# Routing expert slots by token number and gathering their rows, with fp16 bias products and a sum buffer per tile

## The chip, the cores and the metric

The kernel runs on one core of a Trainium2 chip. The metric is the device time of one execution in microseconds, taken as the median of several executions.

## The reference

One decoder layer in fp32: 16 sequences of 100 tokens, width 512. Causal self-attention and cross-attention over 722 context rows come first (16 heads each); then a mixture of eight experts, of which each token takes the two with the largest gates. The part that the change touches:

```python
x = x + attn(layernorm(x), ...)              # causal, rotary, 16 heads
x = x + xattn(layernorm(x), ctx_768, ...)    # 722 context rows, 16 heads
def ffn(x, gate_w, gate_b, expert_w, expert_b):      # x: (16, 100, 512), E = 8
    gates = softmax(einsum('bsh,eh->bse', x, gate_w) + gate_b)
    top_gates, top_idx = top_k(gates, 2)
    expert_out = einsum('bsh,eoh->bseo', x, expert_w) + expert_b
    selected = take_along_axis(expert_out, top_idx[..., None], axis=2)
    return (selected * top_gates[..., None]).sum(axis=2)
x = x + ffn(layernorm(x), ...)
```

## The kernel before

The two attentions are pipelined over the 16 sequences; each engine walks the same list of steps, and small "chunks" of other work fill TensorE between the cross-attention's steps, through four filler PSUM banks. A matmul of high precision is three fp16 products of high and low halves (`split3`). The tokens of the first 14 sequences (11 tiles) are normed, gated and sorted by expert: their rows are stored to DRAM, loaded again, and scattered by GpSimd, twice each, into a zeroed scratch of 29 tiles of 128 slots, so that every tile belongs to one expert. During the last sequence the expert weights are transposed as filler (FW). Then comes the slot stage (ST transposes a slot tile, SM multiplies it by its expert's weights), in which each tile is loaded into a ring of four and its result stored. Last, the two late tiles (sequences 15 and 16) go densely through all eight experts, 16 products, while each early tile's two result rows per token are gathered and added to its residual and its bias product (gates times expert biases, in fp32) in a ring of four sum buffers.

Of the kernel before, what the change touches and what calls it, by code (L numbers as in the profile page):

```python
# [87 lines left out]
CHUNK_KINDS = ("CX", "CK", "CV", "SS", "SP", "MX", "PV", "BV", "FX", "FG", "FW", "FL", "FR", "ST")  # L88
# [26 lines left out]
def moved(steps, name, to):  # L115
# [9 lines left out]
    ["T0a", "exp0a", "PV3", "FW11", "PL"],  # L125
# [5 lines left out]
    ["T1b", "exp1b", "high1a", "PV0", "FW33", "FW40"],  # L131
    ["A2", "max_A2", "low1a", "high1b", "TP", "FW41"],
    ["B2", "max_B2", "low1b", "FW42", "FW43"],
    ["MX2", "SC5", "FW50", "FW51"],
    ["T2a", "exp2a", "FS11", "SC6", "FW52", "FW53"],
    ["T2b", "exp2b", "high2a", "PV1", "FN11", "FW60", "FW61"],
    ["A3", "max_A3", "low2a", "high2b", "FW62", "FW63"],
    ["B3", "max_B3", "low2b", "FX11", "FW70"],
    ["MX3", "SC7", "FL11", "FW71"],
    ["T3a", "exp3a", "SC8", "FW72", "FW73"],  # L140
    ["T3b", "exp3b", "high3a", "PV2", "high3b", "SC9", "SC10"],
]
END_EXTRA = {2: ["PV3", "scale_heads"], 5: ["TT"], 6: ["TP"], 9: ["FS12"], 10: ["FN12"], 11: ["FX12"], 12: ["FL12"],
             13: ["RT10", "RE1"], 14: ["RT11"], 15: ["RT12"], 16: ["RT13"]}
END_STEPS = [["low3a", "low3b", "ST0", "ST1"]] + [
    ([f"ST{j + 2}"] if j + 2 < SLOT_TILES else []) + [f"SM{j}"] + END_EXTRA.get(j + 1, []) for j in range(SLOT_TILES)]

# [20 lines left out]
FFN_KINDS = ("FS", "FN", "FX", "FL", "FG", "FW", "FR", "RT", "RE", "RP", "PL", "SC", "ST", "SM", "BV")  # L168
# [43 lines left out]
def build_layer(nc, x, ctx, sWq, sbq, sWk, sbk, sWv, sbv, sWo, sbo, cWq, cbq, cWkv, cbkv, cWp, cbp,  # L212
                gW, gb, eW, eb, rope, x2_dram, out):
    with ExitStack() as stack:
# [126 lines left out]
        y_again = [y_kept[:, (t + 3) % 4] for t in range(EARLY)]  # L341
# [12 lines left out]
        part_sum, part = ring32["sum"], (ring32["first"], ring32["second"])  # L354
        slotsT = [cv_all[0][:, i * KD * 2 * P:(i + 1) * KD * 2 * P].rearrange("p (s k t) -> p s k t", s=2, k=KD)
                  for i in range(3)]
        route_all = sb("route_all", [P, 5 * TILES * E])
# [20 lines left out]
        gT_tok = after_probs[0:E, 0:TILES * P].rearrange("e (t p) -> e t p", t=TILES)  # L378
        e_bias = after_probs[0:E, TILES * P:TILES * P + D]
# [4 lines left out]
        again_loaded = [sem(f"again_loaded{i}") for i in range(4)]  # L384
# [3 lines left out]
        tokT_ready, tokT_out, eb_ready, eb_out = (sem(n) for n in ("tokT_ready", "tokT_out", "eb_ready", "eb_out"))  # L388
        y_done, bias_out = sem("y_done"), sem("bias_out")
# [85 lines left out]
        def ffn_sync(sp):  # L475
            for t in range(EARLY):
                if t >= 4:
                    store_sum(sp, t - 4)
                    sp.wait_ge(sum_stored[t % 4], 16 * (t // 4))
                sp.dma_start(part_sum[0:tile_rows(t)[1], t % 4], x2_rows(t)).then_inc(sum_loaded[t], 16)  # L480
            for t in range(EARLY - 4, EARLY):
                store_sum(sp, t)
            for t in range(EARLY, TILES):
                at, n = tile_rows(t)
                sp.wait_ge(bias_out, t - EARLY + 1)
                sp.wait_ge(y_done, LATE * (E - 1) + t - EARLY + 1)
                sp.dma_start(out.rearrange("b l d -> (b l) d")[at:at + n], y[t]).then_inc(late_stored, 16)
# [254 lines left out]
        def sync_iteration(sp, it):  # L742
# [28 lines left out]
            if n == B - 2:  # L771
# [4 lines left out]
                for t in range(4):  # L776
                    load_again(sp, t)
# [782 lines left out]
```

## Time and profile before

| what | value |
|---|---|
| median of 3 runs | 1278.73 us (1278.46 to 1280.29) |
| the profiled execution's own time | 1280.48 us |
| its span in the profile | 1278.7 us |
| PE busy | 1194.4 us (93%) |
| DVE busy | 830.7 us (65%) |
| ACT busy | 642.2 us (50%) |
| POOL busy | 729.6 us (57%) |
| mean granted TensorE clock | 0.975 |
| bytes moved by DMA | 93.28 MB, mean 73 GB/s |

PE is TensorE, DVE VectorE, ACT ScalarE, POOL GpSimd, SP SyncE, which issues most DMAs. Busy shares are averages over the whole span; the change acts in its last fifth. From 1040 us the DMA engines are busy 45 to 60% of the time, where most of the earlier slices show 10 to 20%. L12 is line 12 of the kernel.

### The profile page before, as it was taken

What the parts mean: (1) busy time and instruction counts of PE and PEld (TensorE: products, weight loads), DVE (VectorE), ACT (ScalarE), POOL (GpSimd) and SP (SyncE); (2) the same over time, 40 slices, a digit from 0 to 9 for tenths busy, and PEclk for the clock granted to TensorE, in tenths of its full rate; (3) what the DMA queues carried; (4) which work ended last, traced back from release to release, by engine and by line L of the source; (5) the groups of instructions that cost most, each with busy time, mean ns of one, the idle gap of its engine ahead of it and who ended that gap; (6) DMA issues with size and microseconds to landing.
All of it is one profiled execution on the core that took longest, in us unless ns stands there. A gap on an engine that the chain in (4) does not pass through costs nothing.

```text
span 1278.7 us, 43327 instructions
## 1 busy us (share of the span) xinstructions
PE 1194.4 (93%) x19120; PEld 806.8 (63%) x19120; DVE 830.7 (65%) x1455; ACT 642.2 (50%) x946; POOL 729.6 (57%) x690
## 2 busy tenths in 40 slices
PE   4789899999999999999999999999999877699997
PEld 4456576767667676767676767676767555555543
DVE  4658476858585867676767777677777586423156
ACT  4335556556565656565656464646565535533300
POOL 1436656667676766667675857575757455500042
PEclk9799999999999999999999999999999988799999
DMA  8010611010202010101011110101010345455356
GB/s 302 2 42 2 240 44 50 3 59 3 66 4 65 17 44 9 53 17 52 19 50 32 38 48 12 43 17 52 17 58 11 116 159 190 146 159 170 131 163 212
DMA packets 47840, 93.28 MB, mean 73 GB/s; under 512 B 3775, under 2 KB 15351, under 8 KB 47655
## 3 DMA queue, kind: packets, MB, share of 16 engines
q1 hardware_dynamic: 44135, 79.03, 18.7%
q0 software_dynamic: 3520, 11.47, 2.9%
q8 instruction: 154, 2.52, 0.8%
q14 instruction: 31, 0.25, 0.1%
HBM read 60.13 MB, written 30.36 MB: 71 GB/s over the span
## 4 chain that ended last, share of the span: by engine, by line
PE 86%; DVE 4%; DMA 3%; POOL 3%; ACT 2%; issue 1%; another core or an unknown queue 1%; SPq 1%; ACTq 0%; DVEq 0%
PE psum L323 56%; PE psum L922 7%; PE psum L1025 6%; PE psum L1010 5%; PE psum L940 2%; PE psum L899 2%; PE psum L891 1%; DMA bank<-in_L_attn_Wv 1%; DMA out<-bank 1%; PE psum L967 1%; PE psum L855 1%; PE psum L907 1%; DVE xT L1176 1%; POOL bank L1444 1%
## 5 line engine op out<-in xcount | busy, mean ns | idle before, releaser
L1444 POOL TENSOR_TENSOR bank<-prob,bank 128x1200 f16<-128x1200 f32 x128 | 314.6, 2468 | 188.4 <-ACT bank L1120 188.3
L1268 DVE TENSOR_REDUCE c_most<-psum 100x4 f32<-100x1444 f32 x128 | 211.6, 1653 | 14.7 <-PE psum L1010 12.6
L323 PE MATMUL psum<-bank,cT 128*128 128x512 f16 (+1 forms) x864 | 198.7, 379 | 0.1
L323 PE MATMUL psum<-cT,bank 128*128 128x361 f16 x1152 | 196.1, 321 | 0.0
L1111 ACT ACTIVATE prob<-psum 128x1200 f32<-128x1200 f32 x128 | 150.0, 1172 | 76.6 <-PE psum L1025 62.4
L1176 DVE TENSOR_TENSOR cv<-psum,cv 128x512 f16<-128x512 f32 x125 | 86.0, 688 | 107.4 <-ACT cv L1102 57.2
L1120 ACT ACTIVATE bank<-prob 128x1200 f16<-128x1200 f32 x128 | 151.7, 1198 | 1.4
L323 PEld LDWEIGHTS psum<-cT,bank 128*128 128x128 f16 x1152 | 106.1, 99 | 65.5 <-DVE c_raw L1195 3.0
L323 PEld LDWEIGHTS psum<-bank,cT 128*128 128x128 f16 (+1 forms) x864 | 85.1, 101 | 88.2 <-issue 4.1
L1102 ACT ACTIVATE cv<-psum 128x512 f16<-128x512 f32 x96 | 57.4, 598 | 149.9 <-PE psum L323 148.3
L1229 DVE SCALAR_TENSOR_TENSOR bank<-psum,b_part,bank 128x361 f16<-128x361 f32 x128 | 74.4, 592 | 81.1 <-ACT bank L1088 81.1
L1088 ACT ACTIVATE bank<-psum,b_part 128x361 f16<-128x361 f32 x128 | 72.1, 563 | 105.8 <-PE psum L323 105.8
L323 PE MATMUL psum<-xT,bank 128*128 128x100 f16 x2304 | 114.2, 210 | 10.1 <-DVE xT L1176 7.6
L323 PEld LDWEIGHTS psum<-xT,bank 128*128 128x128 f16 x2304 | 108.4, 99 | 16.6 <-DVE xT L1176 12.7
L922 PE MATMUL psum<-cv,bank 128*128 128x65 f16 (+1 forms) x3072 | 107.4, 195 | 1.8 <-POOL bank L1444 1.8
L922 PEld LDWEIGHTS psum<-cv,bank 128*128 128x128 f16 (+1 forms) x3072 | 103.2, 99 | 5.4 <-issue 2.0
L1025 PE MATMUL psum<-cq,bank 32*128 32x100 f16 x4608 | 87.8, 206 | 11.2 <-ACT prob L1111 5.2
L1010 PE MATMUL psum<-bank,cq 32*100 32x361 f16 x1536 | 85.7, 326 | 6.4 <-DVE c_most L1268 5.8
L1025 PEld LDWEIGHTS psum<-cq,bank 32*128 32x128 f16 x4608 | 67.9, 94 | 36.6 <-issue 15.0
L323 PE MATMUL psum<-bank,xT 128*100 128x512 f16 x384 | 88.8, 381 | 0.0
L323 PE MATMUL psum<-bank,cv 128*128 x348 | 79.5, 379 | 0.5 <-issue 0.5
L1431 POOL TENSOR_TENSOR c_raw<-c_raw,s_rinv 100x400 f32<-100x400 f32 x64 | 54.0, 855 | 41.2 <-DVE s_rinv L1339 41.2
(215 smaller groups left out, 1905.8 us busy)
## 6 DMA issues: line engine op xcount, KB each, us to landing
c_raw<-in_ctx SPq DMA_DIRECT2D x16, 960.0 KB
xs_scratch<-y_kept SPq DMA_DIRECT2D x1, 7424.0 KB, 22.8
c_raw<-xs_scratch SPq DMA_DIRECT2D x29, 256.0 KB, 2.7
ys_scratch<-bank SPq DMA_DIRECT2D x29, 256.0 KB, 2.0
bank<-in_L_ffn_expert_w SPq DMA_DIRECT2D x7, 1024.0 KB, 7.7
x_in<-in_x SPq DMA_DIRECT2D x16, 200.0 KB
x_scratch<-x_out SPq DMA_DIRECT2D x16, 200.0 KB
y_kept<-x_scratch SPq DMA_DIRECT2D x10, 256.0 KB, 3.2
```

The costliest lines, as they stand in the source:

```text
L323: last = pe.matmul(out_ap, a(pa), b(pb), start=(i == 0 and j == 0), stop=(i == len(pairs) - 1 and j == 2))
L922: last = pe.matmul(f[:, c * HV:(c + 1) * HV], prob16[i % 2][0:r, at:at + P], cv[odd][0:r, t, HT * i + c, 0:HV], start=t + p == 0, stop=t + ...
L1010: last = pe.matmul(score[0:L, c, 0:HC], cq[it.odd][rows, a, o], split_k[it.odd][rows, b, o, hf * HC:(hf + 1) * HC], start=i == 0, stop=i == 2)
L1025: last = pe.matmul(score[:, c, j * L:(j + 1) * L], minus[rows] if a is None else split_k[it.odd][rows, b, o, t * CW:(t + 1) * CW], max_spl ...
L1088: op = act.activation(split_k[not it.odd][:, 0, i // 2, (i % 2) * HC:(i % 2 + 1) * HC], f[:, 0:HC], ACT.Identity, bias=b_part[:, 3, i // 2 ...
L1102: op = act.activation(cv_half[not it.odd][0:r, i, :, 0], f[0:r, 0:D].rearrange("k (h d) -> k h d", h=H), ACT.Copy)
L1111: act.activation(prob[:, part].rearrange("k (c q) -> k c q", c=HT), score[:, :, 0:3 * L], ACT.Exp, scale=SOFT)\
L1120: act.activation(prob16[o % 2][:, part * PT:(part + 1) * PT], prob[:, part], ACT.Copy).then_inc(prob_high, 1)
L1176: return dve.tensor_tensor(dst, src, high, ALU.subtract)
L1229: op = dve.scalar_tensor_tensor(k[:, 1, i // 2, c], f[:, 0:HC], b_part[:, 3, i // 2:i // 2 + 1], k[:, 0, i // 2, c], ALU.add, ALU.subtract)
L1268: dve.tensor_reduce(c_most[:, hf], score[0:L, :, 0:HC], AXIS.X, ALU.max).then_inc(max_done, 1)
L1444: pool.tensor_tensor(prob16[o % 2][:, (2 + part) * PT:(3 + part) * PT], prob[:, part], prob16[o % 2][:, part * PT:(part + 1) * PT], ALU.su ...
```

## The change

- GpSimd scatters each token's number (one fp32, from an iota) to its two sorted places, into a scratch of 29 x 128 numbers, where it scattered the token's row of 512 before. The zero fill of the scratch shrinks likewise, and the rows are no longer loaded again before the scatter.
- At the start of the slot stage SyncE loads the numbers as 29 rows, TensorE transposes them (SI), VectorE makes them integers, and GpSimd gathers each slot tile's rows by them (SG), into the same ring of four.
- The bias products take fp16 operands: gates and biases are split into high and low halves, stacked along the contraction (rows 0, 32 and 64 of 72), so that one product holds all three terms. They (BS), and the transposes of the gates ahead of them (GT), are chunks of the slot stage, where they came between the dense products before.
- Each early tile has a sum buffer of its own; residuals are loaded in the slot stage and get their bias there. The dense part of VectorE then only adds the two gathered parts, from the fourth dense product on.
- The residual rows of the last two sequences are written by VectorE straight into the late tiles, without a store and a load. The norm, transpose and gate logits of the first late tile (FS11, FN11, FX11, FL11) move from the last sequence to the slot stage.

```diff
@@ -122,28 +122,32 @@
     ["low3a", "A0", "max_A0", "SC1", "FW00", "FW01"],
     ["B0", "max_B0", "low3b", "FW02", "FW03"],
     ["MX0", "SC2", "FW10"],
-    ["T0a", "exp0a", "PV3", "FW11", "PL"],
+    ["T0a", "exp0a", "PV3", "FW11"],
     ["T0b", "exp0b", "high0a", "FW12", "FW13"],
     ["A1", "max_A1", "low0a", "high0b", "FW20", "FW21"],
     ["B1", "max_B1", "low0b", "scale_heads", "FW22", "FW23"],
     ["MX1", "SC3", "FW30", "FW31"],
     ["T1a", "exp1a", "SC4", "TT", "FW32"],
-    ["T1b", "exp1b", "high1a", "PV0", "FW33", "FW40"],
+    ["T1b", "exp1b", "high1a", "PV0", "SC5", "FW33", "FW40"],
     ["A2", "max_A2", "low1a", "high1b", "TP", "FW41"],
     ["B2", "max_B2", "low1b", "FW42", "FW43"],
-    ["MX2", "SC5", "FW50", "FW51"],
-    ["T2a", "exp2a", "FS11", "SC6", "FW52", "FW53"],
-    ["T2b", "exp2b", "high2a", "PV1", "FN11", "FW60", "FW61"],
+    ["MX2", "SC6", "FW50", "FW51"],
+    ["T2a", "exp2a", "SC7", "GZ", "FW52", "FW53"],
+    ["T2b", "exp2b", "high2a", "PV1", "SC8", "FW60", "FW61"],
     ["A3", "max_A3", "low2a", "high2b", "FW62", "FW63"],
-    ["B3", "max_B3", "low2b", "FX11", "FW70"],
-    ["MX3", "SC7", "FL11", "FW71"],
-    ["T3a", "exp3a", "SC8", "FW72", "FW73"],
-    ["T3b", "exp3b", "high3a", "PV2", "high3b", "SC9", "SC10"],
+    ["B3", "max_B3", "low2b", "FW70"],
+    ["MX3", "SC9", "FW71"],
+    ["T3a", "exp3a", "SC10", "FW72", "FW73"],
+    ["T3b", "exp3b", "high3a", "PV2", "high3b", "PL"],
 ]
-END_EXTRA = {2: ["PV3", "scale_heads"], 5: ["TT"], 6: ["TP"], 9: ["FS12"], 10: ["FN12"], 11: ["FX12"], 12: ["FL12"],
-             13: ["RT10", "RE1"], 14: ["RT11"], 15: ["RT12"], 16: ["RT13"]}
-END_STEPS = [["low3a", "low3b", "ST0", "ST1"]] + [
-    ([f"ST{j + 2}"] if j + 2 < SLOT_TILES else []) + [f"SM{j}"] + END_EXTRA.get(j + 1, []) for j in range(SLOT_TILES)]
+END_EXTRA = {1: ["EB", "G30"], 2: ["PV3", "scale_heads", "FS11"], 3: ["FN11"], 4: ["GT0"], 5: ["TT", "FX11"],
+             6: ["TP", "FS12"], 7: ["GT1", "FN12", "FL11"], 9: ["FX12"],
+             10: ["FL12"], 11: ["RT10", "RE1"], 12: ["RT11"], 13: ["RT12"], 14: ["RT13", "G31"], 16: ["GT2"], 17: ["GT3"],
+             18: ["BS0", "BS1"], 19: ["BS2"], 20: ["BS3", "BS4"], 21: ["BS5"], 22: ["BS6", "BS7"], 23: ["BS8"],
+             24: ["BS9", "BS10"], 25: ["BS11", "BS12"]}
+END_STEPS = [["low3a", "SI", "SG0", "SG1", "SG2", "SG3", "low3b", "ST0", "ST1"]] + [
+    ([f"ST{j + 2}"] if j + 2 < SLOT_TILES else []) + [f"SM{j}"] + ([f"SG{j + 4}"] if j + 4 < SLOT_TILES else []) +
+    END_EXTRA.get(j + 1, []) for j in range(SLOT_TILES)]
...
-        y_again = [y_kept[:, (t + 3) % 4] for t in range(EARLY)]
         raw_e = [(bank[:, (e + 1) * KD * 2 * D:(e + 2) * KD * 2 * D].bitcast(F32) if e < E - 1 else
                   c_flat[:, 0:KD * D]).rearrange("p (o h) -> p o h", o=KD) for e in range(E)]
 
-        xn_dram = nc.dram_tensor("xn_scratch", (EARLY * P, D), F32, kind="Internal").ap()
-        xs_dram = nc.dram_tensor("xs_scratch", (SLOTS, D), F32, kind="Internal").ap()
+        xn_dram = nc.dram_tensor("xn_scratch", (EARLY_ROWS, D), F32, kind="Internal").ap()
+        ids_dram = nc.dram_tensor("ids_scratch", (SLOTS, 1), F32, kind="Internal").ap()
         ys_dram = nc.dram_tensor("ys_scratch", (SLOTS, D), F32, kind="Internal").ap()
         ring32 = {k: v[:, 0:4 * KD * P].rearrange("p (i d) -> p i d", i=4)
                   for k, v in (("slots", c_flat),
-                               ("slots_out", prob16[0].bitcast(F32)), ("sum", prob16[1].bitcast(F32)),
+                               ("slots_out", prob16[0].bitcast(F32)),
                                ("first", cT[:].rearrange("p k s c -> p (k s c)").bitcast(F32)),
...
                                ("second", w_cross["p"].rearrange("p k s f -> p (k s f)").bitcast(F32)))}
         slots, slots_out = ring32["slots"], ring32["slots_out"]
-        part_sum, part = ring32["sum"], (ring32["first"], ring32["second"])
+        part = ring32["first"], ring32["second"]
+        row_sum = ([y_kept[:, i] for i in range(4)] + [cv_all[1].bitcast(F32)[:, i * D:(i + 1) * D] for i in range(6)] +
+                   [prob16[1].bitcast(F32)[:, 0:D]])
+        STACK = 72
+        stack_at = 3 * KD * P
+        stack_space = cv_all[0].bitcast(F32)[:, stack_at:stack_at + TILES * (STACK + E // 2) + D // 2]
+        gates_stack = stack_space[:, 0:TILES * STACK].rearrange("p (t s) -> p t s", t=TILES)
+        gates_high = stack_space[:, TILES * STACK:TILES * (STACK + E // 2)].bitcast(F16)\
...
-        def load_again(sp, t):
-
-            at, n = tile_rows(t)
-            if t >= 4:
-                sp.wait_ge(scattered[t % 4], 32 * (t // 4))
-            sp.dma_start(y_again[t][0:n], xn_dram[at:at + n]).then_inc(again_loaded[t % 4], 16)
-
-        ORDER = ([("slots", j, None) for j in range(SLOT_TILES)] +
-                 [("dense", e, t) for e in range(E) for t in range(EARLY, TILES)])
-        PLACE_CONSTS = 8
-
-        def dense_count(i):
-
-            return sum(o[0] == "dense" for o in ORDER[:i + 1])
-
-        GATES_AT = SLOT_TILES + 1
-        BIAS_FROM = len(ORDER) - TILES
-        BIAS_ORDER = tuple(range(EARLY, TILES)) + tuple(range(EARLY))
-
-        def bias_at(i):
-
-            n = i - BIAS_FROM
-            return n if 0 <= n < TILES else None
+        ORDER = [(e, t) for e in range(E) for t in range(EARLY, TILES)]
+        FIRST_SUM = 3
...
-            sp.dma_start(out.rearrange("b l d -> (b l) d")[at:at + n], part_sum[0:n, t % 4])\
+            sp.dma_start(out.rearrange("b l d -> (b l) d")[at:at + n], row_sum[t][0:n])\
               .then_inc(sum_stored[t % 4], 16)
 
-        def load_slots(sp, j):
-            sp.dma_start(slots[:, j % 4], xs_dram[j * P:(j + 1) * P]).then_inc(slots_loaded[j % 4], 16)
+        def load_sum(sp, t):
+            sp.dma_start(row_sum[t][0:tile_rows(t)[1]], x2_rows(t)).then_inc(sum_loaded[t], 16)
+
+        def store_late(sp, t):
+            at, n = tile_rows(t)
+            sp.dma_start(out.rearrange("b l d -> (b l) d")[at:at + n], y[t]).then_inc(late_stored, 16)
...
         def ffn_tensor(pe):
-            def turn_gates():
-                pe.wait_ge(route, 2 * ROUTED)
-                for i in range(TILES):
-                    if i % 4 == 0 and i >= 8:
-                        pe.wait_ge(tokT_out, i // 4 - 1)
-                    last = pe.transpose(psum[0:E, 6 + i // 4 % 2, (i % 4) * P:(i % 4 + 1) * P], gates[:, i], ident[:])
-                    if i % 4 == 3 or i == TILES - 1:
-                        last.then_inc(tokT_ready, 1)
-
-            def bias(n):
-                t = BIAS_ORDER[n]
-                if n == 0:
-                    pe.wait_ge(tokT_out, (TILES + 3) // 4)
-                    pe.wait_ge(e_bias_loaded, 16)
-                if n >= 2:
-                    pe.wait_ge(bias_out, n - 1)
-                pe.matmul(psum[:, 6 + n % 2, 0:D], gT_tok[:, t], e_bias, start=True, stop=True).then_inc(eb_ready, 1)
-
-            pe.wait_ge(chunk_out, ALL_CHUNKS)
-            for i in range(SLOT_TILES, len(ORDER)):
-                _, e, t = ORDER[i]
-                if ORDER[i - 4][0] == "dense":
-                    pe.wait_ge(y_done, dense_count(i - 4))
+            for i, (e, t) in enumerate(ORDER):
+                if i < 4:
+                    pe.wait_ge(slot_out, SLOT_TILES - 3 + i)
                 else:
-                    pe.wait_ge(slot_out, ORDER[i - 4][1] + 1)
-                split3(pe, psum[0:L, i % 4, 0:D], [(lambda p, k=k: xT3[t][:, p, k], lambda p, k=k: wT_all[:, e, k, p])
-                                                   for k in range(KD)]).then_inc(y_ready, 1)
-                if i == GATES_AT:
-                    turn_gates()
-                if bias_at(i) is not None:
-                    bias(bias_at(i))
+                    pe.wait_ge(y_done, i - 3)
+                split3(pe, psum[0:L, (SLOT_TILES + i) % 4, 0:D],
+                       [(lambda p, k=k: xT3[t][:, p, k], lambda p, k=k: wT_all[:, e, k, p])
+                        for k in range(KD)]).then_inc(y_ready, 1)
...
+        def dve_stack_zero(dve):
+
+            dve.memset(gates_stack, 0.0).then_inc(stack_zeroed, 1)
+            dve.memset(e_bias_raw, 0.0).then_inc(stack_zeroed, 1)
+
+        def dve_stack(dve, part):
+
+            tiles = routed_tiles(part)
+            dve.wait_ge(route, ROUTED * (part + 1))
+            if part == 0:
+                dve.wait_ge(stack_zeroed, 2)
+            dve.tensor_copy(gates_high[:, tiles], gates[:, tiles]).then_inc(stack_high, 1)
+            dve.wait_ge(stack_high, part + 1)
+            for i in range(2):
+                dve.tensor_copy(gates_stack[:, tiles, DH * i:DH * i + E], gates_high[:, tiles]).then_inc(stacked, 1)
+            dve.tensor_tensor(gates_stack[:, tiles, 2 * DH:2 * DH + E], gates[:, tiles], gates_high[:, tiles],
+                              ALU.subtract).then_inc(stacked, 1)
+
+        def dve_bias_split(dve):
+
+            dve.wait_ge(e_bias_loaded, 48)
+            dve.tensor_copy(e_bias, e_bias_raw).then_inc(eb_high, 1)
+            dve.wait_ge(eb_high, 1)
+            low = slice(DH, DH + E)
+            dve.tensor_tensor(e_bias[low], e_bias_raw[low], e_bias[low], ALU.subtract).then_inc(eb_split, 1)
...
         def ffn_vector(dve):
-            def add_part(n, t):
-
-                dve.wait_ge(eb_ready, n + 1)
-                dve.wait_ge(sum_loaded[t], 16)
-                s = part_sum[:, t % 4]
-                dve.tensor_tensor(s, psum[:, 6 + n % 2, 0:D], s, ALU.add).then_inc(bias_out, 1)
-                dve.wait_ge(bias_out, n + 1)
+            def add_parts(t):
+
                 dve.wait_ge(parts_loaded[t], 32)
-                dve.wait_ge(g_part_set, 2)
+                s = row_sum[t]
                 dve.scalar_tensor_tensor(s, part[0][:, t % 4], g_part[:, 0, t:t + 1], s, ALU.mult, ALU.add)\
                    .then_inc(sum_step, 1)
                 dve.wait_ge(sum_step, t + 1)
@@ -666,33 +647,38 @@
                    .then_inc(sum_done, 1)
 
             dve.wait_ge(chunk_out, ALL_CHUNKS)
-            for i in range(SLOT_TILES, len(ORDER)):
-                _, e, t = ORDER[i]
-                dve.wait_ge(y_ready, dense_count(i))
-                if dense_count(i) > LATE:
-                    dve.wait_ge(y_done, dense_count(i) - LATE)
-                dve.scalar_tensor_tensor(y[t], psum[0:L, i % 4, 0:D], g_scaled[0:L, t, e:e + 1], y[t],
+            dve.wait_ge(g_part_set, 2)
+            for i, (e, t) in enumerate(ORDER):
+                dve.wait_ge(y_ready, i + 1)
+                if i >= LATE:
+                    dve.wait_ge(y_done, i + 1 - LATE)
+                dve.scalar_tensor_tensor(y[t], psum[0:L, (SLOT_TILES + i) % 4, 0:D], g_scaled[0:L, t, e:e + 1], y[t],
                                          ALU.mult, ALU.add).then_inc(y_done, 1)
-                n = bias_at(i)
-                if n is not None:
-                    if n < LATE:
-                        dve.wait_ge(eb_ready, n + 1)
-                        dve.wait_ge(y_done, dense_count(i))
-                        late = y[BIAS_ORDER[n]]
-                        dve.tensor_tensor(late, psum[0:L, 6 + n % 2, 0:D], late, ALU.add).then_inc(bias_out, 1)
-                        dve.wait_ge(bias_out, n + 1)
-                    else:
-                        add_part(n, BIAS_ORDER[n])
+                if FIRST_SUM <= i < FIRST_SUM + EARLY:
+                    add_parts(i - FIRST_SUM)
 
         def pool_scatter(pool, t):
 
             n = tile_rows(t)[1]
             if t == 0:
                 pool.wait_ge(placed, 1)
-            pool.wait_ge(again_loaded[t % 4], 16 * (t // 4 + 1))
+                pool.wait_ge(place_consts, PLACE_CONSTS)
+                pool.wait_ge(slots_zeroed, 16)
             for i in range(2):
-                pool.indirect_dma_start(xs_dram[:, :], bass.IndirectOffsetOnAxis(ap=slot_i[0:n, i, t:t + 1], axis=0),
-                                        y_again[t][0:n], None).then_inc(scattered[t % 4], 16)
+                pool.indirect_dma_start(ids_dram[:, :], bass.IndirectOffsetOnAxis(ap=slot_i[0:n, i, t:t + 1], axis=0),
+                                        token[0:n, t:t + 1], None).then_inc(scattered[t % 4], 16)
+
+        def pool_slots(pool, j):
+
+            if j == 0:
+                pool.wait_ge(y_stored, 16 * EARLY)
+                pool.wait_ge(chunk_out, its[B - 1].done("FW73"))
+                pool.wait_ge(chunk_out, its[B].done("SI"))
+            if j >= 4:
+                pool.wait_ge(chunk_out, its[B].done(f"ST{j - 4}"))
+            pool.indirect_dma_start(slots[:, j % 4], None, xn_dram[:, :],
+                                    bass.IndirectOffsetOnAxis(ap=row_of[:, j:j + 1], axis=0))\
+                .then_inc(slots_loaded[j % 4], 16)
...
-                sp.dma_start(xs_dram.rearrange("(j p) d -> p j d", p=P),
-                             y_kept[:, 0].unsqueeze(1).to_broadcast([P, SLOT_TILES, D])).then_inc(slots_zeroed, 16)
+                sp.dma_start(ids_dram.rearrange("(j p) o -> j (p o)", p=P), y_kept[0:SLOT_TILES, 0, 0:P])\
+                  .then_inc(slots_zeroed, 16)
...
-                sp.wait_ge(y_stored, 16 * EARLY)
-                sp.wait_ge(chunk_out, it.done(f"FL{EARLY - 1}"))
-                for t in range(4):
-                    load_again(sp, t)
                 sp.wait_ge(chunk_out, it.done("SO"))
                 load_expert(sp, E - 1)
                 sp.wait_ge(chunk_out, it.done("OP"))
@@ -786,34 +768,21 @@
             sp.wait_ge(exp_done, 2 * GROUPS * (B - 1))
             for e in range(3, E - 1):
                 load_expert(sp, e)
-            for t in range(4, EARLY):
-                if t == 8:
-                    sp.wait_ge(chunk_out, it.done("TP"))
-                    sp.dma_start(x2_dram[B - 2], x_out[:]).then_inc(x2_stored, 16)
-                load_again(sp, t)
-                if t == 8:
-                    load_y(sp, EARLY)
+            sp.wait_ge(stack_zeroed, 2)
+            for i in range(3):
+                sp.dma_start(e_bias_raw[DH * i:DH * i + E], eb).then_inc(e_bias_loaded, 16)
 
         def end_loads(sp, it):
 
             all_scattered(sp)
-            sp.wait_ge(chunk_out, its[B - 1].done("FW73"))
-            for j in range(4):
-                load_slots(sp, j)
+            sp.dma_start(slot_rows, ids_dram.rearrange("(j p) o -> j (p o)", p=P)).then_inc(ids_loaded, 16)
             for j in range(SLOT_TILES):
-                if j + 4 < SLOT_TILES:
-                    sp.wait_ge(chunk_out, it.done(f"ST{j}"))
-                    load_slots(sp, j + 4)
                 if j >= 2:
                     store_slots(sp, j - 2)
-                if j == 4:
-                    sp.wait_ge(prob_low, 2 * GROUPS * B)
-                    sp.dma_start(e_bias, eb).then_inc(e_bias_loaded, 16)
-                if j == 7:
-                    sp.wait_ge(chunk_out, it.done("TP"))
-                    sp.dma_start(x2_dram[B - 1], x_out[:]).then_inc(x2_stored, 16)
-                if j == 8:
-                    load_y(sp, TILES - 1)
+                if 4 <= j < 4 + EARLY:
+                    if j == 4:
+                        sp.wait_ge(chunk_out, it.done("PV3"))
+                    load_sum(sp, j - 4)
             for j in range(SLOT_TILES - 2, SLOT_TILES):
                 store_slots(sp, j)
 
@@ -965,6 +934,18 @@
                 pe.wait_ge(slots_loaded[i % 4], 16 * (i // 4 + 1))
                 for k in range(KD):
                     last = pe.transpose(f[:, k * P:(k + 1) * P], slots[:, i % 4, k * P:(k + 1) * P], ident[:])
+            elif kind == "SI":
+                pe.wait_ge(ids_loaded, 16)
+                last = pe.transpose(f[:, 0:SLOT_TILES], slot_rows, ident[0:SLOT_TILES, 0:SLOT_TILES])
+            elif kind == "GT":
+                tiles = range(4 * i, min(4 * i + 4, TILES))
+                pe.wait_ge(stacked, 3 * sum(routed_tiles(p).start < tiles.stop for p in range(2)))
+                for t in tiles:
+                    last = pe.transpose(f[0:STACK, t % 4 * P:(t % 4 + 1) * P], gates_stack[:, t], ident[:])
+            elif kind == "BS":
+                pe.wait_ge(chunk_out, it.done(f"GT{i // 4}"))
+                pe.wait_ge(eb_split, 1)
+                last = pe.matmul(f[:, 0:D], gT_tok[:, i], e_bias, start=True, stop=True)
...
-                if not (n < 2):
+                if 2 <= n < B - 1:
                     dve.wait_ge(x2_stored, 16 * (n - 1))
-                op = dve.scalar_tensor_tensor(x_out[:], f[0:L, 0:D], PSCALE, buf[:], ALU.mult, ALU.add)
...
+            elif kind == "SI":
+                op = dve.tensor_copy(row_of[:], f[:, 0:SLOT_TILES])
+            elif kind == "GT":
+                tiles = range(4 * i, min(4 * i + 4, TILES))
+                dve.wait_ge(prob_low, 2 * GROUPS * B)
+                op = dve.tensor_copy(gT_tok[:, tiles.start:tiles.stop].rearrange("e t p -> e (t p)"),
+                                     f[0:STACK, 0:len(tiles) * P])
+            elif kind == "BS":
+                if i < EARLY:
+                    dve.wait_ge(sum_loaded[i], 16)
+                    op = dve.tensor_tensor(row_sum[i], f[:, 0:D], row_sum[i], ALU.add)
+                else:
+                    op = dve.tensor_tensor(y[i], f[0:L, 0:D], y[i], ALU.add)
```

## Rows read from the trace of the kernel before

**Rows 1.** Chain of waits, from the end of the slots: start us, us, what.

```profile
1217.90 0.87 PE psum L498 x8
...
1225.00 1.05 PE psum L509 x2
1226.06 2.72 PE psum L323 x12
...
1273.04 0.75 DVE bank L665
```

**Rows 2.** Timeline of 1098 to 1122 us; in brackets idle before and releaser.

```profile
1111.33 1.17 ACT L1111 ACTIVATE prob<-psum 128x1200 f32<-128x1200 f32 x1 [7.04 <-remote]
...
1116.13 4.88 POOL L1444 TENSOR_TENSOR bank<-prob,bank 128x1200 f16<-128x1200 f32 x2 [6.38 <-ACT bank L1120]
...
1117.27 1.37 PE L967 MATMUL psum<-ident,c_raw 128*128 128x128 f32 x8 [0.78 <-DMA c_raw<-xs_scratch]
```

**Rows 3.** DMA issues of 1040 to 1279 us: tiles, queue, count, us to landing.

```profile
cT<-ys_scratch,slot_i POOLq DMA_INDIRECT x11, 4.5
```

More of the change, by code:

```diff
@@ L87 @@
 CHUNKS = ("X1T", "X2T", "SQ", "SK", "CQ", "SV", "SO", "OP", "TT", "TP")
-CHUNK_KINDS = ("CX", "CK", "CV", "SS", "SP", "MX", "PV", "BV", "FX", "FG", "FW", "FL", "FR", "ST")
+CHUNK_KINDS = ("CX", "CK", "CV", "SS", "SP", "MX", "PV", "BV", "FX", "FG", "FW", "FL", "FR", "ST", "SI", "GT", "BS")
 def is_chunk(name):
@@ L167 @@
     [f"ST{j}" for j in range(SLOT_TILES)])
-FFN_KINDS = ("FS", "FN", "FX", "FL", "FG", "FW", "FR", "RT", "RE", "RP", "PL", "SC", "ST", "SM", "BV")
+FFN_KINDS = ("FS", "FN", "FX", "FL", "FG", "FW", "FR", "RT", "RE", "RP", "PL", "SC", "SI", "SG", "ST", "SM", "BV", "GZ", "EB", "G3", "GT", "BS")
 class Iteration:
@@ L353, in build_layer @@
         slots, slots_out = ring32["slots"], ring32["slots_out"]
-        part_sum, part = ring32["sum"], (ring32["first"], ring32["second"])
+        part = ring32["first"], ring32["second"]
[6 more added lines that the diff above has]
+        gates_high = stack_space[:, TILES * STACK:TILES * (STACK + E // 2)].bitcast(F16)\
+            .rearrange("p (t e) -> p t e", t=TILES)
+        e_bias_raw = x_norm[1][0:STACK]
+        e_bias = stack_space[0:STACK, TILES * (STACK + E // 2):].bitcast(F16)
         slotsT = [cv_all[0][:, i * KD * 2 * P:(i + 1) * KD * 2 * P].rearrange("p (s k t) -> p s k t", s=2, k=KD)
                   for i in range(3)]
+        token, row_of = sb("token", [P, EARLY]), sb("row_of", [P, SLOT_TILES], mybir.dt.int32)
+        slot_rows = y_kept[0:SLOT_TILES, 3, 0:P]
         route_all = sb("route_all", [P, 5 * TILES * E])
@@ L377, in build_layer @@
         after_probs = prob[:].rearrange("p i n -> p (i n)")
-        gT_tok = after_probs[0:E, 0:TILES * P].rearrange("e (t p) -> e t p", t=TILES)
-        e_bias = after_probs[0:E, TILES * P:TILES * P + D]
+        gT_tok = after_probs[0:STACK, 0:TILES * P // 2].bitcast(F16).rearrange("e (t p) -> e t p", t=TILES)
         g_loaded, e_bias_loaded, gates_zeroed = sem("g_loaded"), sem("e_bias_loaded"), sem("gates_zeroed")
@@ L383, in build_layer @@
         y_stored = sem("y_stored")
-        again_loaded = [sem(f"again_loaded{i}") for i in range(4)]
+        ids_loaded = sem("ids_loaded")
         e_loaded = [sem(f"e_loaded{e}") for e in range(E)]
@@ L387, in build_layer @@
         route, g_exp = sem("route"), sem("g_exp")
-        tokT_ready, tokT_out, eb_ready, eb_out = (sem(n) for n in ("tokT_ready", "tokT_out", "eb_ready", "eb_out"))
-        y_done, bias_out = sem("y_done"), sem("bias_out")
+        stack_zeroed, stack_high, stacked = sem("stack_zeroed"), sem("stack_high"), sem("stacked")
+        eb_high, eb_split = sem("eb_high"), sem("eb_split")
+        y_done = sem("y_done")
         late_stored = sem("late_stored")
@@ L432, in store_y @@
             sp.dma_start(xn_dram[at:at + n], y_norm[t][0:n]).then_inc(y_stored, 16)
[L434 to L456 removed]
+        ORDER = [(e, t) for e in range(E) for t in range(EARLY, TILES)]
+        FIRST_SUM = 3
+        PLACE_CONSTS = 9
         def store_sum(sp, t):
@@ L476, in ffn_sync @@
             for t in range(EARLY):
[L477 to L481, printed above, removed]
                 store_sum(sp, t)
             for t in range(EARLY, TILES):
[L484 to L487, printed above, removed]
+                sp.wait_ge(y_done, len(ORDER) - (TILES - 1 - t))
+                store_late(sp, t)
             for i in range(4):
@@ L551, in act_route @@
             act.activation(gates[:, routed_tiles(part)], gates[:, routed_tiles(part)], ACT.Exp).then_inc(g_exp, 1)
-        def ffn_scalar(act):
-            act.wait_ge(prob_low, 2 * GROUPS * B)
-            for g in range((TILES + 3) // 4):
-                act.wait_ge(tokT_ready, g + 1)
-                n = min(4, TILES - 4 * g)
-                act.activation(gT_tok[:, 4 * g:4 * g + n].rearrange("e t p -> e (t p)"),
-                               psum[0:E, 6 + g % 2, 0:n * P], ACT.Copy).then_inc(tokT_out, 1)
         def dve_route(dve, part, stage):
@@ L581, in dve_route @@
             if stage == 0:
-                last = TILES - 1 if part else EARLY - 1
-                dve.wait_ge(chunk_out, its[B if part else B - 2].done(f"FL{last}"))
+                dve.wait_ge(chunk_out, its[B if part else B - 2].done(f"FL{tiles.stop - 1}"))
                 step(dve.tensor_reduce(most, g, AXIS.X, ALU.max))
@@ L1156, in _ @@
             pipeline(act, act_iteration)
-            ffn_scalar(act)
         def dve_cross_weights(dve, i):
@@ L1212, in dve_chunk @@
                 dve.wait_ge(x_biased, 2 * n)
-                if not (n < 2):
+                if 2 <= n < B - 1:
                     dve.wait_ge(x2_stored, 16 * (n - 1))
-                op = dve.scalar_tensor_tensor(x_out[:], f[0:L, 0:D], PSCALE, buf[:], ALU.mult, ALU.add)
+                op = dve.scalar_tensor_tensor(x_out[:] if n < B - 1 else y[EARLY + n - (B - 1)], f[0:L, 0:D], PSCALE,
+                                              buf[:], ALU.mult, ALU.add)
             elif kind == "CX":
@@ L1287, in ffn_stats @@
             n = y[t].shape[0]
-            dve.wait_ge(y_loaded[t], 16)
+            if t < EARLY:
+                dve.wait_ge(y_loaded[t], 16)
+            else:
+                dve.wait_ge(chunk_out, its[B + t - EARLY - 1].done("TP"))
             if t >= 2:
@@ L1318, in dve_iteration @@
                         dve_place(dve, None)
+                    elif name == "GZ":
+                        dve_stack_zero(dve)
+                    elif name == "EB":
+                        dve_bias_split(dve)
+                    elif name[:2] == "G3":
+                        dve_stack(dve, int(name[2]))
                     elif name[:4] == "max_":
@@ L1478, in pool_iteration @@
                         pool_scatter(pool, int(name[2:]))
+                    elif name[:2] == "SG":
+                        pool_slots(pool, int(name[2:]))
                 if n < 0 and h == 7:
@@ L1497, in _ @@
             pool.iota(steps[:], pattern=[[P, EARLY]], base=0, channel_multiplier=0,
+                      allow_small_or_imprecise_dtypes=True).then_inc(place_consts, 1)
+            pool.iota(token[:], pattern=[[P, EARLY]], base=0, channel_multiplier=1,
                       allow_small_or_imprecise_dtypes=True).then_inc(place_consts, 1)
```

## The prediction

> From the slot stage on TensorE sets the pace: it runs without a gap, and only the last sums and stores follow it. So what leaves TensorE there leaves the time.
>
> Removed: 13 fp32 bias products of 1.05 us and 13 gate transposes of about 0.11 us, 15.1 us in all [rows 1]. Their successors stand in the slot stage, also on TensorE: a 512-column fp16 product takes 2.72/12 = 0.23 us, so 13 cost 2.9 us; the transposes cost 1.4 us again, and the late tile's transposes and logits, moved in, and the number transpose about 1.2 us by their sizes. Net gain 9.6 us [rows 1]. The end gains about 2 us more: the last early sum now lies two dense products ahead of the end, where it ended at 1273.8, followed by a full tile's store [rows 1].
>
> The second gain is a stall. ScalarE's last exp waited 7.0 us for something outside the engines, TensorE stood still behind it, and the rows' scatters were then filling the queues [rows 2]. I read it as an instruction fetch held up by that traffic, which shrinks to numbers; I count 6 us.
>
> The loss is the hand-over to the slots. TensorE reached the first slot at 1117.3. Now the numbers must be transposed, GpSimd finishes its first low half (2.4 us, to 1118.6), and only then gathers, 4.5 us to landing plus an issue: about 1124, 6 us lost [rows 2, 3].
>
> Sum: -9.6 - 2 - 6 + 6 = -11.6, so 1267 us.
>
> Strongest way to the other side: the stall stays, since 22 scatters are still issued, the hand-over costs 11 us, and the denser gathers and stores of the last 42 us run 3 us behind the shortened dense part, with no gain at the end: 1278.7 - 9.6 + 11 + 3 = 1283 us.
>
> I expect 1267 us, 1258 to 1275; faster 0.91, same 0.02, slower 0.07.

## The result

| | before | after |
|---|---|---|
| median | 1278.91 us (1277.06 to 1280.56, 8 runs) | 1274.72 us (1272.54 to 1279.13, 8 runs) |
| ratio to before | | 0.9961, 95% interval 0.9951 to 0.9972 |
| profiled execution, its span | 1280.48 us, 1278.7 us | 1272.54 us, 1270.8 us |
| bytes moved by DMA | 93.28 MB | 76.32 MB |

The kernel is 4.2 us faster by the medians (3.6 to 6.3 us by the ratio's interval), where 11.6 were forecast. The profiled execution of after is the fastest of its eight and that of before lies 1.6 us above its median, so the two spans are 7.9 us apart. The stages below are read from this pair, and the size of the gain from the medians.

The busy times on the page of after:

```profile
PE 1184.1 (93%) x19108; PEld 805.5 (63%) x19108; DVE 837.1 (66%) x1472; ACT 641.6 (50%) x942; POOL 760.8 (60%) x720
```

The chain of waits of after, from the last attention step to the end (start us, us, what); its line of L948 answers to the bias products (L509) of [rows 1], its last line to the last one there:

```profile
1113.62 0.28 DVE past L630
...
1114.34 1.91 DVE expert_i L633
...
1117.29 0.76 issue
1118.05 1.00 POOL c_raw L679
...
1120.62 3.67 DMA c_raw<-xn_scratch,row_of
1124.43 1.08 PE psum L936 x4
1125.52 5.02 PE psum L327 x12
...
1130.97 2.59 PE psum L327 x12
...
1196.41 0.43 PE psum L948 x2
...
1266.45 0.74 DVE b_so L655
```

Two bias products take 0.43 us here, in the slot stage, where two took 2.1 between the dense products. The chain enters the slots through VectorE's table of experts (L630 to L633) and GpSimd's issues, and then the third gather, as the third tile's transposes stand ahead of the first product in the list of steps. The first slot's 12 products take 5.02 us and the second's 2.59: TensorE's granted clock had fallen to 0.5 of full speed (1.2 GHz) at 1099.4 us, while TensorE worked with short idle times, and rose only at 1130.1. In the kernel before it fell at 1099.7 and was back at 1116.8 us, ahead of the first slot.

The timeline of after at the places of [rows 2]:

```profile
1069.03 1.17 ACT L1092 ACTIVATE prob<-psum 128x1200 f32<-128x1200 f32 x1 [5.91 <-remote]
...
1111.22 1.17 ACT L1092 ACTIVATE prob<-psum 128x1200 f32<-128x1200 f32 x1 [3.08 <-remote]
...
1121.40 1.09 PE L936 MATMUL psum<-ident,c_raw 128*128 128x128 f32 x4 [6.82 <-DMA c_raw<-xn_scratch,row_of]
```

ScalarE still waits for nothing that the trace can name, 9.0 us in two places against 10.4 before, and TensorE has 6.8 us of idle time ahead of the first slot, against 0.8.

Where the time went is seen stage by stage. The borders are the starts of ScalarE's 128 cross-attention exps (eight a sequence), of its 29 slot evictions and of the last matmul of TensorE's last product, read from the traces; in us, one profiled execution each:

| stage | before | after | difference |
|---|---|---|---|
| start to the 5th exp | 131.9 | 131.6 | -0.3 |
| 5th to 9th exp (second half of the first sequence) | 37.8 | 30.9 | -6.9 |
| to the first exp of the last sequence | 883.6 | 883.0 | -0.6 |
| to the last exp (last sequence) | 60.4 | 65.7 | +5.3 |
| to the first slot eviction (hand-over) | 9.7 | 19.4 | +9.7 |
| to the last slot eviction | 89.2 | 94.4 | +5.2 |
| to the last product (dense part) | 57.1 | 41.0 | -16.1 |
| to the end | 8.8 | 4.8 | -4.0 |

What TensorE waited for in the kernel before, 130 to 172 us (total us, times, longest us):

```profile
PE psum L323 <- issue: 2.5, 1, 2.5
PE psum L855 <- issue: 2.5, 1, 2.5
```

The same answer for the kernel after has neither line.

### The profile page after: what moved, and what is told of

It is laid out like the page before. It is cut to its first block, busy times and chain, and to the rows that moved or that the text cites. A ratio compares the mean times of both kernels' runs of the same rounds, so it can differ in the third digit from the quotient of the medians.

```text
span 1270.8 us, 43310 instructions
## 1 busy us (share of the span) xinstructions
PE 1184.1 (93%) x19108; PEld 805.5 (63%) x19108; DVE 837.1 (66%) x1472; ACT 641.6 (50%) x942; POOL 760.8 (60%) x720
## 2 busy tenths in 40 slices
DMA packets 39276, 76.32 MB, mean 60 GB/s; under 512 B 3906, under 2 KB 15540, under 8 KB 39092
## 3 DMA queue, kind: packets, MB, share of 16 engines
q1 hardware_dynamic: 34308, 60.20, 15.1%
## 4 chain that ended last, share of the span: by engine, by line
PE 84%; POOL 5%; DVE 4%; issue 2%; DMA 2%; ACT 2%; another core or an unknown queue 0%; SPq 0%; POOLq 0%; ACTq 0%; DVEq 0%
PE psum L327 54%; PE psum L891 7%; PE psum L1006 7%; PE psum L991 5%; PE psum L909 2%; PE psum L868 2%; PE psum L860 1%; DMA bank<-in_L_attn_Wv 1%; PE psum L936 1%; POOL cT L692 1%; PE psum L876 1%; PE psum L824 1%; POOL w_cross_p L692 1%; DVE xT L1156 1%; POOL bank L1447 1%
## 5 line engine op out<-in xcount | busy, mean ns | idle before, releaser
L327 PE MATMUL psum<-xT,bank 128*128 128x100 f16 x2304 | 110.6, 207 | 7.6 <-DVE xT L1156 7.6
L327 PEld LDWEIGHTS psum<-xT,bank 128*128 128x128 f16 x2304 | 105.0, 97 | 13.9 <-DVE xT L1156 12.7
```

The lines of the kernel that those rows point to most:

```text
L327: last = pe.matmul(out_ap, a(pa), b(pb), start=(i == 0 and j == 0), stop=(i == len(pairs) - 1 and j == 2))
```

## The experiments

Each is the kernel after with one edit, and each diff shows its main lines. The ratios are to the kernel before, timed in the same session (1280.6 to 1280.9 us here, against 1278.9 in the result above), so runs are compared by their ratios and not by their medians.

### The zeros written again

```diff
...
+                sp.dma_start(xs_dram.rearrange("(j p) d -> p j d", p=P),
+                             y_kept[:, 0].unsqueeze(1).to_broadcast([P, SLOT_TILES, D])).then_inc(slots_zeroed, 16)
```

> The kernel after, with the 7.4 MB of zeros written again to a scratch of row size in the iteration of the second sequence; nothing reads it. Theory: the two traces part by 7.3 us between the 4th and the 8th cross-attention exp and keep that distance, because in the kernel before TensorE stood still twice for 2.5 us without a wait that the trace can name while the DMA engines were full with the zeros, and its clock fell. Then this run takes 1274.7 + 7 = about 1282 us, and the two gaps are back. Rival: the gaps came from something else of the earlier order; then 1274 to 1276 us.

Measured: 1279.48 us, ratio 0.9995 (0.9981 to 1.0008), so 4.3 us slower than the kernel after by the ratios. The 5th to the 9th exp took 36.7 us, against 30.9 after and 37.8 before, and TensorE's unnamed wait was back, once (waits of 130 to 172 us):

```profile
PE psum L327 <- issue: 2.7, 1, 2.7
```

The stage lost 5.8 us in this profile, and the whole less than the expected 7. Of the two waits of 2.5 us one came back, and the granted clock fell too: 0.52 in 152 to 159 us here and 0.51 in 161 to 164.5 in the kernel before, where the kernel after keeps 1.00. The rival falls.

### The scatters left out

```diff
-            for i in range(2):
-                pool.indirect_dma_start(ids_dram[:, :], bass.IndirectOffsetOnAxis(ap=slot_i[0:n, i, t:t + 1], axis=0),
-                                        token[0:n, t:t + 1], None).then_inc(scattered[t % 4], 16)
...
+            pool.iota(y_kept[0:SLOT_TILES, 1, 0:P], pattern=[[1, P]], base=0, channel_multiplier=45,
+                      allow_small_or_imprecise_dtypes=True).then_inc(place_consts, 1)
```

> The kernel after without its 22 scatters of token numbers; the scratch holds made-up numbers from an iota, so slot tiles gather other tokens' rows and the expert part of the result is meaningless. Theory: the scatters, not the bytes they move, hold up the last sequence (ScalarE waits of 5.9 and 3.1 us, TensorE gaps of up to 1.3 us, each beside a run of scatters), and their landing delays the loading of the numbers. Then the waits of the last sequence all but vanish and the run takes 1265 to 1268 us. Rival: the waits belong to the expert weights' loads or to the last sequence as such; then both waits stay and the run takes 1273 to 1275 us.

Measured: 1253.11 us, ratio 0.9784 (0.9764 to 0.9803), 22.6 us below the kernel after by the ratios, two to three times what the theory gave. The last sequence took 44.6 us instead of 65.7. ScalarE's waits there, 1040 us to the last exp, first in the kernel after, then without scatters:

```profile
ACT bank L1074 <- PE psum L927: 15.4, 10, 4.4
ACT prob L1092 <- PE psum L1006: 10.6, 6, 4.3
ACT prob L1092 <- remote: 9.0, 2, 5.9
```

```profile
ACT bank L1072 <- PE psum L925: 12.5, 10, 2.4
ACT max_high L1063 <- PE psum L879: 3.8, 3, 1.5
ACT prob L1090 <- PE psum L1004: 2.1, 4, 0.7
```

The unnamed wait is gone, and ScalarE's exps hardly wait for TensorE, since its gaps are gone as well: TensorE's waits in the kernel after held these lines, and without scatters none of "issue".

```profile
PE psum L1006 <- issue: 4.7, 8, 1.2
...
PE psum L891 <- issue: 1.6, 2, 1.3
PE psum L927 <- issue: 0.8, 1, 0.8
```

What the scatters do to the queues is seen beside the loads of expert weights. The DMA part of 1040 to 1065 us, in 40 slices (busy tenths of the 16 engines, then GB/s), of the kernel after and then without scatters:

```profile
DMA  9999897899965799999994996983799968310000
GB/s 285 387 400 272 177 167 161 200 246 184 46 46 43 288 416 417 371 354 253 85 43 52 59 108 46 105 72 43 105 361 217 144 79 187 134 43 26 1 0 1
```

```profile
DMA  0009589999789999999999510000000000100000
GB/s 0 0 0 79 131 305 416 390 364 269 256 292 400 403 416 380 406 423 377 370 393 374 216 56 23 13 0 0 0 0 0 0 0 0 26 0 0 0 0 0
```

Four loads of 1 MB stand in both. Without scatters they go through at mostly 370 to 420 GB/s and are done in some 14 us. With eight scatters of 512 bytes each among them the engines are as busy, for 22 us, at down to 43 GB/s. The busy time is booked on the loads and not on the scatters. The queues in the same 25 us (packets, MB, share of the 16 engines' time), in the kernel after and then without scatters; q1 carries the loads, q0 the scatters:

```profile
q1 hardware_dynamic: 2063, 4.09, 84.6%
q0 software_dynamic: 288, 0.01, 0.9%
```

```profile
q1 hardware_dynamic: 2112, 4.19, 48.1%
```

So the loads' own packets last longer beside the scatters. That is not so beside scatters of whole rows. The kernel before, 1044 to 1069 us, with the same four loads and seven scatters of rows among them:

```profile
DMA  0000324999999989999999999999999997100000
GB/s 0 26 0 0 52 56 111 360 416 390 374 374 400 311 295 344 338 354 406 410 397 406 410 429 400 397 393 429 406 390 413 387 338 275 49 16 0 0 0 0
```

After the loads the DMA engines of the kernel after are hardly busy (mean 3 GB/s), and still the packets of the instruction queue, 16 KB each, are slow there. That queue from 1065 to 1100 us, in the kernel after, in the run further down that scatters rows again, and without scatters:

```profile
q8 instruction: 3, 0.05, 1.8%
```

```profile
q8 instruction: 3, 0.05, 0.8%
```

```profile
q8 instruction: 4, 0.07, 0.7%
```

By these shares of 16 engines' 35 us a packet took 3.4, 1.5 and 1.0 us.

The scatters also come with a lower clock: in the last sequence TensorE was busy for 43.5 us at a mean granted clock of 0.76 in the kernel after, and for 35.1 us at 0.89 without them.

### GpSimd kept busy, nothing scattered

```diff
...
+                for k, w in enumerate((D, D // 8)):
+                    if 4 * t + 2 * i + k:
+                        pool.wait_ge(spent, 4 * t + 2 * i + k)
+                    pool.tensor_tensor(y_kept[:, 2, 0:w], y_kept[:, 2, 0:w], y_kept[:, 2, 0:w],
+                                       ALU.subtract).then_inc(spent, 1)
...
```

> The kernel without scatters of the earlier run, with GpSimd kept busy in the place of each of the 22: two subtractions on a spare tile of 512 and of 64 columns, each waited for, about 1.25 us together as one scatter with its gap took; no descriptor is written and nothing is moved. The expert part of the result stays meaningless. Theory: the 21 us that the scatters cost in the last sequence are hold-ups of the other engines by the scatters as transfers (ScalarE waited 5.9 and 3.1 us with nothing due, TensorE had gaps in the middle of a group), not GpSimd's time; then the ratio to the kernel before is that of the run without scatters, 0.978 to 0.981. Rival: GpSimd's 28 us push back its low halves, and these the score pipeline; then most of the 21 us return, a ratio of 0.990 to 0.996, with ScalarE and TensorE waiting for GpSimd by name.

Measured: 1258.34 us, ratio 0.9831 (0.9802 to 0.986). The pair took 1.47 us in the trace (a run of 12 took 8.88), more than a scatter's 1.26, so it overstates GpSimd's share. The last sequence took 49.2 us. Of the 21.1 us that the scatters cost there, at most 4.6 are GpSimd's time, with TensorE waiting for it by name:

```profile
PE psum L896 <- POOL bank L1452: 3.0, 1, 3.0
```

The other 16.5 us are put down to the scatters as transfers, by elimination. The ratio is just above the theory's band and far below the rival's.

### Slot tiles loaded plainly

```diff
-END_STEPS = [["low3a", "SI", "SG0", "SG1", "SG2", "SG3", "low3b", "ST0", "ST1"]] + [
+END_STEPS = [["low3a", "low3b", "ST0", "ST1"]] + [
...
+                sp.dma_start(slots[:, j % 4], xn_dram[j % 10 * P:(j % 10 + 1) * P]).then_inc(slots_loaded[j % 4], 16)
```

> The kernel after with its scatters, but the numbers are neither loaded nor transposed, and SyncE loads the slot tiles as plain blocks of the stored rows, in token order, so the expert part of the result is meaningless. Theory: the hand-over to the slots costs about 9.6 us against the kernel before, 6.7 of waiting and 2.9 of a slower TensorE clock behind it, and the gathers of the later slots cost nothing. Then this run takes about 1265 us. Rival: what delays the first slot is the order of VectorE's and GpSimd's other work at that place, with or without the numbers; then no less than 1272 us.

Measured: 1267.57 us, ratio 0.9902 (0.9882 to 0.9921), 7.5 us below the kernel after by the ratios; the hand-over took 14.5 us instead of 19.4, and the slot stage 94.4 in both. The time is 2.6 us above the theory's and below the rival's. The theory is right about half of the hand-over and about the later gathers, which cost nothing. The other half stays without any numbers. The timeline of this run shows it:

```profile
1111.27 1.92 DVE L633 TENSOR_SCALAR expert_i<-expert_f 1x29 int32<-1x29 f32 x1
...
1113.54 2.23 DVE L635 TENSOR_TENSOR g_pick<-route_all 128x88 f32<-128x88 f32 x1
...
1115.97 1.88 DVE L1165 TENSOR_TENSOR cv<-psum,cv 128x512 f16<-128x512 f32 x3
```

```profile
1117.77 4.45 PE L327 MATMUL psum<-bank,cv 128*128 x10 [2.59 <-DVE cv L1165]
```

The first slot was in and transposed from 1111.3 us on; its low half waited on VectorE behind the table of experts, and its products again ran at 1.2 GHz (4.88 us for 12).

### The table of experts at its old place

```diff
-    ["T0a", "exp0a", "PV3", "FW11"],
+    ["T0a", "exp0a", "PV3", "FW11", "PL"],
...
-    ["T3b", "exp3b", "high3a", "PV2", "high3b", "PL"],
+    ["T3b", "exp3b", "high3a", "PV2", "high3b"],
```

> The kernel after with VectorE's table of experts and gate parts (PL) back where it stood before, early in the last sequence, in place of just ahead of the cast of the slots' token numbers. Theory: the 3.6 us of it lie on the chain from the numbers to the first gather, where the transposed numbers waited 2.7 us for VectorE; then the run takes 1271.5 to 1272.5 us. Rival: GpSimd frees itself only at 1116.2 us from the first low half, and its next issue follows 0.8 us behind the cast, so that at most 1 us comes back: 1273.7 us or more.

Measured: 1270.87 us, ratio 0.9927 (0.9912 to 0.9943), 4.3 us below the kernel after by the ratios. The hand-over took 16.9 us instead of 19.4. VectorE and GpSimd, from the timeline:

```profile
1114.67 0.19 DVE L1231 CAST row_of<-psum 128x29 int32<-128x29 f32 x1 [1.41 <-PE psum L939]
```

```profile
1116.61 1.00 POOL L679 DMA_INDIRECT c_raw<-xn_scratch,row_of  x1 [0.16 <-issue]
```

The cast follows the transposed numbers at once, and the gather is now held only by GpSimd's low half, to 1116.45. The first gather is issued 1.9 us sooner behind the last exp, and the first products take 4.35 us instead of 5.02. The rival falls. The time is 0.6 us below the theory's band; of the 4.3 us the profile accounts for 2.5 at the hand-over, and the 1.0 of the last sequence can be chance.

### Rows scattered again, the rest of the change kept

```diff
+            pool.wait_ge(again_loaded[t % 4], 16 * (t // 4 + 1))
             for i in range(2):
-                pool.indirect_dma_start(ids_dram[:, :], bass.IndirectOffsetOnAxis(ap=slot_i[0:n, i, t:t + 1], axis=0),
-                                        token[0:n, t:t + 1], None).then_inc(scattered[t % 4], 16)
+                pool.indirect_dma_start(xs_dram[:, :], bass.IndirectOffsetOnAxis(ap=slot_i[0:n, i, t:t + 1], axis=0),
+                                        y_again[t][0:n], None).then_inc(scattered[t % 4], 16)
```

The zero fill, the loads ahead of the scatter and SyncE's loads of the slot tiles are those of the kernel before; SI and SG are gone.

> The kernel after with its first half undone: rows of 512 are loaded again and scattered into the zeroed scratch of row size, slot tiles are loaded from it by SyncE, and there are no token numbers; the fp16 bias products, the sum buffer per tile, the direct writing of the late residuals and the places of the steps stay as in the kernel after. Theory from the two traces: against the kernel before only the 12 us of TensorE and the 3 us of the end are gained, so the ratio is 0.987 to 0.989, below that of the kernel after (0.996), since the zero fill's 7.3 us lost here are less than the hand-over's 9.6 and the last sequence's 5 us. Rival: the last sequence's 5 us come from the moved steps and not from what is scattered, and then the ratio is 0.991 to 0.993; if numbers instead of rows were worth something in the scatter itself, it would be above 0.996.

Measured: 1272.8 us, ratio 0.9934 (0.991 to 0.9959). The theory's 0.987 to 0.989 is missed, and the intervals do not part it from the kernel after for sure (0.9951 to 0.9972). By stages: dense part 41.0 and end 4.7 us as after, slot stage 94.5, 5th to 9th exp 37.8 as before; but the hand-over took 14.2 us, not 9.7, as the table of experts stands late here too, and the last sequence 62.4. The chain of waits at the hand-over:

```profile
1120.88 1.82 DVE past L639
...
1123.14 1.91 DVE expert_i L642
```

So the fp16 and sum-buffer half gives 14.9 us by its stages (-16.1 - 4.0 + 5.2), of which the moved table takes 4.5 back at once. With numbers scattered the last sequence took 64.6 to 67.2 us in four profiles, with rows 60.4 and 62.4 in two: numbers were no gain there, and may be a loss of a few us, which so few executions leave open. TensorE's two unnamed waits of 2.5 us stood at 130 to 172 us in this run too, with the zeros.

## Why the gain was a third of the forecast

The forecast was 1267 us and the kernel took 1274.7, with a ratio of 0.9961 (0.9951 to 0.9972); the spans of the profiled executions are 1278.7 and 1270.8 us. The main cause: TensorE's saved work came as forecast and more, but the scatters still hold up the last sequence as transfers, although they carry numbers now, and the hand-over to the slots became longer than was reckoned. With the 22 scatters left out, which makes its output meaningless, the kernel took 1253.1 us, a ratio of 0.978, and the last sequence 44.6 us instead of 65.7. A gain that was not foreseen, of 6.9 us from the smaller zero fill, hides part of these misses: that the time still lies inside the forecast's 1258 to 1275 us, at its very edge, is luck.

1. **The bias products** (forecast -9.6 us). Right in kind, low in size. The dense part fell from 57.1 to 41.0 us, where 15.1 were reckoned, and the slot stage grew by 5.2, where 5.5 were: -10.9 us net. A fp32 bias product took 1.05 us; a fp16 one with three terms stacked took 0.215.

2. **The end** (forecast -2 us). -4.0. Before, the sum buffers' ring of four had loads wait for stores, and the last chain was load, three VectorE steps, store. The forecast had the last gathered sum two dense products ahead of the end. It came later, from 1264.2 to 1265.8 us while the last product ran, and two additions of 0.75 us and the stores follow. The chain of waits of the kernel after runs there through GpSimd's 22 gathers, one after another from 1229 to 1259 us, and TensorE's last product ends at the same time, so a still shorter dense part alone would likely gain little.

3. **The stall** (forecast -6 us: fewer bytes, no stall). This step failed. It read ScalarE's wait of 7.0 us in the last sequence as an instruction held up by the bytes of the scattered rows. The bytes went, and the last sequence became longer, 65.7 against 60.4 us; ScalarE's unnamed waits there were 9.0 against 10.4 us. They left only with the scatters, when the sequence took 44.6 us. With rows scattered again in place of numbers, and the rest of the change kept, it took 62.4. So the 22 scatters cost some 18 us as rows and 21 as numbers: most of the cost does not go with the bytes. Of the 21.1 us at most 4.6 are GpSimd's own time: with GpSimd kept busy for longer than the scatters took and nothing scattered, the sequence took 49.2 us. The other 16.5 are the scatters' as transfers, found by this difference. Part of them goes with a lower clock of TensorE, granted at 0.76 on average with the scatters and at 0.89 without. Two kinds of transfers were slower beside the numbers: the weight loads, which fell to as low as 43 GB/s where they ran at some 400 without scatters, and the packets of instructions, which took 3.4 us each after the loads had ended, against 1.0 without scatters and 1.5 beside rows. The Trainium skill, DMA: Bandwidth & Descriptors, Specifications, puts the smallest transfer for full rate at 512 bytes, and says that below it the engine reads, modifies and writes. The trace agrees in part: the loads ran at some 400 GB/s beside seven scatters of rows, each of as many elements, and slowed beside elements of 4 bytes; but it books only 0.9% of the engines' time on the scatters themselves, and no run shows what they do in the engines. The forecast's other way rightly had the stall stay and the hand-over near its size (11 us), but its third term, 3 us more at the end, did not come.

4. **The hand-over** (forecast +6 us). +9.7. By the forecast's own terms TensorE was to reach the slots at about 1124 us instead of 1117.3, which is 6.7 and not 6. Counted from ScalarE's last exp, TensorE reached the first slot after 10.2 us, as these terms give, where it took 3.5 before. That this fits is in part luck: VectorE's table of experts (small instructions of 3.6 us in all that find each slot tile's expert) had been moved to just ahead of the cast of the numbers and held the gather for 1.8 us behind GpSimd's low half, which the forecast had not seen, while the first gather landed 3.3 us after its issue began, where 5.5 were reckoned. What is missing from the sum is the 2.9 us behind that, up to the first eviction. TensorE's granted clock fell to 1.2 GHz at 1099.4 us, much as in the kernel before (1099.7). There it was back at 2.4 GHz at 1116.8 us, before the first slot; here TensorE stood still for 6.8 us ahead of the slot, and the clock came back at 1130.1, behind its products. The first 12 products took 5.02 us against 2.76 before, and the transposes ahead of them were slower too. With the table put back at its early place the kernel took 1270.9 us (ratio 0.9927) and the hand-over 16.9 instead of 19.4. With plain loads in place of the gathers, but the table left late, it was 14.5. So the numbers and gathers alone cost 7.2 us over the 9.7 of before, the late table alone 4.8, and both together 9.7, as they overlap.

5. **Not in the sum: the zero fill.** It shrinks from 7.4 MB to 15 KB, and the forecast gave that no price. In the kernel before TensorE stood still twice for 2.5 us with nothing to wait for while 7.4 MB of zeros kept the DMA engines busy at about 400 GB/s, and the stage took 37.8 us against 30.9 after. With the zeros written again it took 36.7 and the kernel 1279.5 us, a ratio of 0.9995 (0.9981 to 1.0008) against 0.9961. TensorE's granted clock fell to half for some us behind the waits in both, and not in the kernel after. Without this unforeseen gain, about as large as the measured one, the kernel would hardly have been faster.

6. **Numbers in place of rows.** This half of the change, for all its steps, gained nothing that the runs can tell: with rows loaded and scattered again, the zeros of before and the slot tiles loaded as before, and the rest of the change kept, the kernel took 1272.8 us, a ratio of 0.9934 (0.991 to 0.9959) against 0.9961 (0.9951 to 0.9972). What it saves on the zeros (6.9 us) it loses at the hand-over (5.2) and in the last sequence (3.3).

So the sum went -0.9 (start and middle), -6.9 (zeros), +5.3 (last sequence), +9.7 (hand-over), -10.9 (products), -4.0 (end), -7.7 with rounding, for spans 7.9 us apart; the medians, over eight executions each, keep 4.2 of it. Why TensorE and ScalarE stand still with nothing due was not shown directly. That their instructions come late fits all runs: TensorE's gaps lie inside one group of equal matmuls, those above 0.7 us stand only beside the zeros or in the stage of the scatters, and the instruction packets are slow in that stage. No record ties one gap to one packet.

## What to carry to other kernels

Do not price a scatter by its bytes: 22 scatters of up to 128 elements cost some 20 us here, as rows of 2 KB and as numbers of 4 bytes. Whether the cost follows the number of elements was not varied. Look at DMA busy share and GB/s side by side: engines busy at a tenth of the rate mean that the packets in flight are held up, and a queue's own share can hide who holds them. A transfer whose data nobody awaits can still cost time, so look for unnamed waits of the engines around every large one, early in the kernel too. When data goes from one engine to the next at a stage's border, read what stands in each engine's order just ahead of its step; moving a 3.6 us table away from there brought 2.5 us at the hand-over and 4.3 in all by the ratios, about as much as the whole change had.

## What the runs showed of the hardware

A small VectorE instruction beside a long GpSimd one lasted up to twelve times as long. The table's conversion of 29 numbers, in the kernel before and in the kernel after:

```profile
1060.86 0.17 DVE L647 TENSOR_SCALAR expert_i<-expert_f 1x29 int32<-1x29 f32 x1
```

```profile
1114.34 1.91 DVE L633 TENSOR_SCALAR expert_i<-expert_f 1x29 int32<-1x29 f32 x1
...
1113.57 2.65 POOL L1447 TENSOR_TENSOR bank<-prob,bank 128x1200 f16<-128x1200 f32 x1 [8.53 <-ACT bank L1101]
```

Both end at 1116.2 us. It took 1.91 to 2.09 us at this place in five further runs, and never ended ahead of GpSimd's operation; in the kernel before, and with the table at its early place, GpSimd stood still beside it. The Trainium skill, SBUF — State Buffer, SBUF: two separate sides, calls the port pair that VectorE and GpSimd share an exclusive lock, held for the whole instruction; it names for VectorE's side only instructions in a two-port mode or with two inputs in SBUF. The trace agrees: an instruction of 0.17 us lost 1.7, while the table's reduction just ahead of it (L632) took 0.38 us beside GpSimd's operation as it did in the kernel before.
